# Attention row pass run 30 steps ahead of the column pass, with maxima turned in six transposes and three shared row-score slots

## What was changed

One loop over `c` from -30 to 143 replaces the loop over groups. At each `c` TensorE does column step `c` (if it is at least 0) and row step `c + 30` (if it is below 144), half by half in turn. Maxima are laid out padded to 32 columns a head, so that six transposes turn all four heads at once; VectorE copies the result once into `maxrow`, and four DMAs on the sync queue place it in `stackQ`. Row scores, turned maxima, sums and spreads take turns in three banks (5, 6, 7), by a numbering computed ahead. Column scores go half by half through banks 2 to 4, and the exponential is taken half by half. The products with the values come 16 matmuls at a time every second step. The first projections use five banks.

```diff
+LEAD = 30
-SUM_STEP, SPREAD_STEP = 2, 14
+SUM_STEP, SPREAD_STEP = 7, 12
+def max_step(c):
+    r = c + LEAD
+    return r // 24 - 1 if r % 24 == 1 and 24 < r <= STEPS + 1 else None
...
# SyncE
+            def load_maxima(G):
+                k = slot["max", G]
+                sp.wait_ge(row_free[k % 3], k // 3 + 1)
+                for s in range(4):
+                    load(stackQ[SK:SK + 3, G % 3, s], maxrow[32 * s:32 * s + 3], ld_max)
             for G in range(B * AG):
                 store_split(G)
-                if G >= 1:
+                if 1 <= G < 4:
                     load_stacks(G - 1)
-            load_stacks(B * AG - 1)
+            load_maxima(0)
+            load_maxima(1)
+            for G in range(3, B * AG):
+                load_stacks(G)
+                load_maxima(G - 1)
+            load_maxima(B * AG - 1)
...
# VectorE
             def max_rows(G):
-                for s in range(4):
-                    dve.wait_ge(m_T, 4 * G + s + 1)
-                    v.tensor_copy(stackQ[SK:SK + 3, G % 3, s], ps[SK:SK + 3, MAX_BANK[s]].bitcast(BF16)[:, 0:S]).then_inc(m_sb, 1)
+                k = slot["max", G]
+                dve.wait_ge(m_T, G + 1)
+                if G >= 1:
+                    dve.wait_ge(ld_max, 64 * G)
+                v.tensor_copy(maxrow[:], ps[:, 5 + k % 3].bitcast(BF16)[:, 0:S]).then_inc(row_free[k % 3], 1)
+            for c in range(-LEAD, STEPS):
+                r = c + LEAD
+                if r < STEPS:
+                    row_max(r, 0)
+                    row_max(r, 1)
+                    if r < 18:
+                        projected(18 + r)
+                    if r % 24 == 23:
+                        max_parts(r // 24)
+                if max_step(c) is not None:
+                    max_rows(max_step(c))
+                if c >= 24 and c % 24 == SUM_STEP:
+                    invert(c // 24 - 1)
...
# ScalarE
+            for u in range(STEPS):
+                if u >= NPB:
+                    act.wait_ge(pv_done, (u - NPB) // 4 + 1)
+                for half in range(2):
+                    act.wait_ge(st_ps, 2 * u + half + 1)
+                    sc_.activation(pbuf[:, u % NPB, half * HALF:(half + 1) * HALF], ps[:, 2 + (2 * u + half) % 3, 0:HALF],
+                                   ACT.Exp).then_inc(p_sb, 1)
+                if u >= 24 and u % 24 == 3:
+                    values_out(u // 24 - 1)
+                if u >= 24 and u % 24 in (SPREAD_STEP + 1, SPREAD_STEP + 2):
+                    spread(u // 24 - 1, u % 24 - SPREAD_STEP - 1)
...
# TensorE
+            def column_scores(u, half):
+                G, n = u // 24, u % 24
+                if n == 0 and half == 0:
+                    pe.wait_ge(ld_max, 64 * (G + 1))
+                k = 2 * u + half
+                if k >= 3:
+                    pe.wait_ge(p_sb, k - 2)
+                scores(stackK, stackQ, G, n // 4, n % 4, half, SK + 3, ps[:, 2 + k % 3, 0:HALF]).then_inc(st_ps, 1)
+            def max_rows(G):
+                pe.wait_ge(m_parts, G + 1)
+                bank = bank_for(slot["max", G])
+                for qi in range(TB):
+                    last = tr(ps[:, bank].bitcast(BF16)[:, qi * P:(qi + 1) * P],
+                              mxp[:, 4 * qi:4 * qi + 4].rearrange("p a b -> p (a b)"), identb[:])
+                last.then_inc(m_T, 1)
+            for c in range(-LEAD, STEPS):
+                r = c + LEAD
+                if c == 0:
+                    pe.wait_ge(qkv_sb, 36)
+                for half in range(2):
+                    if c >= 0:
+                        column_scores(c, half)
+                    if r < STEPS:
+                        row_scores(r, half)
+                if r < 18:
+                    project(18 + r)
+                if max_step(c) is not None:
+                    max_rows(max_step(c))
+                if c >= 24 and c % 24 == SUM_STEP:
+                    sums(c // 24 - 1)
+                if c >= 24 and c % 24 in (SPREAD_STEP, SPREAD_STEP + 1):
+                    spread(c // 24 - 1, c % 24 - SPREAD_STEP)
+                if c >= 4 and c % 2 == 1:
+                    values(c // 4 - 1, c % 4 // 2)
+            for half in range(2):
+                values(STEPS // 4 - 1, half)
             sums(B * AG - 1)
```

More of the change, by code:

```diff
@@ L53 @@
 NPB = 8
-MAX_BANK = (6, 7, 4, 5)
-SUM_STEP, SPREAD_STEP = 2, 14
+STEPS = 24 * B * AG
+LEAD = 30
+SUM_STEP, SPREAD_STEP = 7, 12
 NEG = -1.0e30
@@ L80, in ln_chunks, with score_slots @@
     return (2, 0, 1) if k == 0 else (0, 1, 2)
+def max_step(c):
+    r = c + LEAD
+    return r // 24 - 1 if r % 24 == 1 and 24 < r <= STEPS + 1 else None
+def score_slots():
+    slot = {}
+    for c in range(-LEAD, STEPS):
+        r, G = c + LEAD, c // 24 - 1
+        for half in range(2 if r < STEPS else 0):
+            slot["row", r, half] = len(slot)
+        if max_step(c) is not None:
+            slot["max", max_step(c)] = len(slot)
+        if G >= 0 and c % 24 == SUM_STEP:
+            slot["sum", G] = len(slot)
+        if G >= 0 and c % 24 in (SPREAD_STEP, SPREAD_STEP + 1):
+            slot["spread", G, c % 24 - SPREAD_STEP] = len(slot)
+    for name in (("sum", B * AG - 1), ("spread", B * AG - 1, 0), ("spread", B * AG - 1, 1)):
+        slot[name] = len(slot)
+    return slot
 def build(nc, a, out):
@@ L254, in build @@
         mxr = sb("mxr", [P, 24])
-        mxp = sb("mxp", [P, 24, 4], BF16)
+        mxp = sb("mxp", [P, 24, 32], BF16)
+        maxrow = sb("maxrow", [P, S], BF16)
+        slot = score_slots()
         split_rows = nc.dram_tensor("split_rows", [B * AG, 2, 3, P, S], BF16, kind="Internal").ap()
@@ L312, in build @@
         pv_done = sem("pv_done")
-        qkv_ps, qkv_sb, s_ps, s_max, m_T, m_sb, m_parts, st_ps, p_sb, o_sb, r_ps, r_sb, r_inv, r_wide, rT_ps, o_n, pr_ps, h_att = map(
-            sem, "qkv_ps qkv_sb s_ps s_max m_T m_sb m_parts st_ps p_sb o_sb r_ps r_sb r_inv r_wide rT_ps o_n pr_ps h_att".split())
+        qkv_ps, qkv_sb, s_ps, m_T, m_parts, st_ps, p_sb, o_sb, r_ps, r_wide, rT_ps, o_n, pr_ps, h_att = map(
+            sem, "qkv_ps qkv_sb s_ps m_T m_parts st_ps p_sb o_sb r_ps r_wide rT_ps o_n pr_ps h_att".split())
+        row_free = [sem(f"row_free_{i}") for i in range(3)]
+        ld_max = sem("ld_max")
         part1, part2, part3, ones_k = map(sem, "part1 part2 part3 ones_k".split())
@@ L442, in load_stacks @@
                 if G >= 3:
-                    sp.wait_ge(st_ps, 24 * (G - 2))
+                    sp.wait_ge(st_ps, 48 * (G - 2))
                 for w, stack in enumerate((stackQ, stackK)):
@@ L447, in load_stacks @@
                              split_rows[G, w, pair[w]].rearrange("(s r) n -> r s n", s=4)[0:AD], ld_stack[G % 3])
+            def load_maxima(G):
[3 more added lines that the diff above has]
+                    load(stackQ[SK:SK + 3, G % 3, s], maxrow[32 * s:32 * s + 3], ld_max)
             for G in range(B * AG):
                 store_split(G)
-                if G >= 1:
+                if 1 <= G < 4:
                     load_stacks(G - 1)
-            load_stacks(B * AG - 1)
-            sp.wait_ge(st_ps, 24 * B * AG)
+            load_maxima(0)
[4 more added lines that the diff above has]
+            load_maxima(B * AG - 1)
+            sp.wait_ge(st_ps, 2 * STEPS)
             for k in range(2):
@@ L565, in _ @@
                     for G in range(B * AG):
-                        pool.wait_ge(r_inv, G + 1)
+                        k = slot["sum", G]
+                        pool.wait_ge(row_free[k % 3], k // 3 + 1)
                         if G >= 1:
@@ L572, in _ @@
                         w = oT[:, G % AG, (G // AG) * S:(G // AG + 1) * S]
-                        pool.wait_ge(r_sb, 2 * (G + 1))
+                        for half in range(2):
+                            k = slot["spread", G, half]
+                            pool.wait_ge(row_free[k % 3], k // 3 + 1)
                         g.tensor_tensor(w, w, rec, ALU.mult).then_inc(o_n, 1)
@@ L958, in _ @@
             normalise(2, 2)
+            v.memset(mxp[:], 0.0)
             v.tensor_copy(identb[:], ident[:]).then_inc(masks, 1)
@@ L972, in projected @@
                         dve.wait_ge(part3, n - 2)
-                    v.scalar_tensor_tensor(out=rest[:, n % 3], in0=ps[:, item % 6, 0:HALF],
+                    v.scalar_tensor_tensor(out=rest[:, n % 3], in0=ps[:, item % 5, 0:HALF],
                                            scalar=(1.0 if n % 2 else qscale[:, n // 4 % AG:n // 4 % AG + 1]),
@@ L977, in projected @@
                     dve.wait_ge(qkv_ps, item + 1)
-                    v.tensor_copy(va[:, b * TB + n - 12], ps[:, item % 6, 0:384]).then_inc(qkv_sb, 1)
+                    v.tensor_copy(va[:, b * TB + n - 12], ps[:, item % 5, 0:384]).then_inc(qkv_sb, 1)
             def invert(G):
+                k = slot["sum", G]
                 dve.wait_ge(r_ps, G + 1)
@@ L983, in invert, with row_max, max_parts @@
                     dve.wait_ge(r_wide, G - 1)
```

(107 more changed lines are left out.)

## What the kernel has to compute

```python
def attn(x, w_qkv, b_qkv, scale, w_proj, b_proj):
    b, n, c = x.shape                      # 2, 768, 192
    h = scale.shape[0]; d = c // h         # 12 heads of 16
    qkv = (x @ w_qkv + b_qkv).reshape(b, n, 3, h, d)
    q, k, v = qkv[:, :, 0], qkv[:, :, 1], qkv[:, :, 2]
    attn = jnp.einsum('bihd,bjhd->bhij', q, k) * scale[None, :, None, None]
    mask = jnp.zeros((n, n), dtype=bool).at[1:, 1:].set(jnp.eye(n - 1, dtype=bool))
    attn = jax.nn.softmax(jnp.where(mask[None, None], -jnp.inf, attn), axis=-1)
    out = jnp.einsum('bhij,bjhd->bihd', attn, v).reshape(b, n, c)
    return out @ w_proj + b_proj
```

## The kernel as it stood

| | before |
|---|---|
| time, median of 3 (range) | 1109.58 us (1107.36 to 1109.96) |
| the profiled execution | 1112.08 us, span 1110.2 us |
| TensorE busy | 944.3 us, 85% of the span |
| VectorE busy | 519.4 us, 47% |
| ScalarE busy | 303.3 us, 27% |
| GpSimd busy | 250.1 us, 23% |
| chain that ended last | PE 62%, DVE 14%, POOL 10%, issue 5%, DMA 4% |
| L1225, exponential of a 128x768 tile, x144 | 116.6 us busy, 810 ns each |
| L1569, product with the values, x1152 | 75.3 us busy |

### One profiled run, no edit

The page is one execution under the profiler, slowest core; times in us unless marked ns, Lnnn a source line. Parts: engine busy times, 40 slices in busy tenths (PEclk is TensorE's granted clock), DMA queues, the critical chain, the costliest instruction groups (busy, mean ns, idle before and its releaser), DMA issues.

```text
span 1110.2 us, 15221 instructions
## 1 busy us (share of the span) xinstructions
PE 944.3 (85%) x5646; PEld 643.8 (58%) x5647; DVE 519.4 (47%) x1222; ACT 303.3 (27%) x558; POOL 250.1 (23%) x246
## 2 busy tenths in 40 slices
PE   1676997995999999878689999999989937999994
PEld 1154665674777777554344554554462436999993
DVE  4988166120111111554478767767156991222221
ACT  0000443210222222223206445445623101112110
POOL 7761001053000000543200000000021202544532
PEclk9965698698999999888779899899899877999997
DMA  8400920011111110317900420300017002766651
GB/s 189 150 3 27 299 60 1 1 50 50 37 35 32 35 35 25 106 41 164 164 3 2 87 44 1 44 2 1 1 33 249 0 1 71 216 187 209 214 162 16
DMA packets 76277, 84.57 MB, mean 76 GB/s; under 512 B 12017, under 2 KB 67490, under 8 KB 76216
## 3 DMA queue, kind: packets, MB, share of 16 engines
q1 hardware_dynamic: 66616, 71.04, 23.6%
q0 software_dynamic: 9600, 12.69, 5.0%
HBM read 63.06 MB, written 20.64 MB: 75 GB/s over the span
## 4 chain that ended last, share of the span: by engine, by line
PE 62%; DVE 14%; POOL 10%; issue 5%; DMA 4%; ACT 2%; SPq 1%; DVEq 0%; ACTq 0%; POOLq 0%
PE ps L1534 10%; PE ps L1719 6%; PE ps L1449 5%; PE ps L1569 5%; PE ps L1736 5%; PE ps L1430 4%; PE ps L1431 4%; PE ps L1726 3%; POOL arena L519 3%; POOL arena L513 2%; DVE tidx L1038 2%; DVE tval L1037 2%; POOL sorted_x L544 2%; DVE arena L1040 2%; PE ps L1440 2%
## 5 line engine op out<-in xcount | busy, mean ns | idle before, releaser
L994 DVE TENSOR_REDUCE mxh<-ps 128x1 f32<-128x384 f32 x288 | 156.0, 556 | 45.6 <-PE ps L1537 26.5
L1534 PE MATMUL ps<-arena 96*128 96x384 bf16 (+1 forms) x576 | 153.8, 356 | 18.1 <-DVE mxh L994 11.3
L1225 ACT ACTIVATE arena<-ps 128x768 f32<-128x768 f32 x144 | 116.6, 810 | 106.0 <-PE ps L1534 76.1
L1534 PEld LDWEIGHTS ps<-arena 96*128 96x128 bf16 (+1 forms) x576 | 51.6, 104 | 94.5 <-DVE mxh L994 43.8
L924 DVE COPY arena<-ps 128x768 f32<-128x768 f32 x31 | 29.7, 958 | 160.3 <-PE ps L1440 160.3
L1569 PE MATMUL ps<-arena 128*32 128x192 f32 x1152 | 75.3, 346 | 0.6 <-ACT arena L1225 0.5
L1719 PE MATMUL ps<-arena 128*128 128x192 f32 x384 | 67.5, 334 | 1.3 <-ACT arena L1248 1.3
L609 POOL DMA_INDIRECT out<-arena,slot_id x32 | 46.1, 1441 | 97.9 <-DVE arena L1075 90.5
L1066 DVE TENSOR_TENSOR arena<-arena,ps 128x384 f32<-128x384 f32 x48 | 26.6, 554 | 87.7 <-ACT arena L1254 84.8
L1537 PE MATMUL ps<-negd,identb 128*128 128x128 bf16 x288 | 67.3, 234 | 0.0
L553 POOL DMA_INDIRECT arena<-sorted_y,slots x24 | 23.1, 961 | 196.4 <-DMA sorted_y<-arena 189.5
(11 more groups left out here) (306 smaller groups left out, 1571.4 us busy)
## 6 DMA issues: line engine op xcount, KB each, us to landing
arena<-in_expert_head SPq DMA_DIRECT2D x16, 768.0 KB, 4.4
arena<-in_expert_down SPq DMA_DIRECT2D x16, 576.0 KB, 7.2
split_rows<-arena SPq DMA_DIRECT2D x24, 288.0 KB, 4.7
arena<-split_rows SPq DMA_DIRECT2D x72, 96.0 KB, 4.2
arena<-in_expert_tail SPq DMA_DIRECT2D x16, 384.0 KB, 5.1
arena<-in_down SPq DMA_DIRECT2D x9, 576.0 KB
arena<-in_up SPq DMA_DIRECT2D x9, 384.0 KB
sorted_x<-zero SPq DMA_DIRECT2D x1, 2976.0 KB, 14.7
```

The costliest lines, as they stand in the source:

```text
L994: v.tensor_reduce(mxh[:, n, w % 2:w % 2 + 1], ps[:, 6 + w % 2, 0:HALF], AX.X, ALU.max).then_inc(s_max, 1)
L1225: sc_.activation(pbuf[:, u % NPB].rearrange("p (a b) -> p a b", a=2), ps[:, bank:bank + 2, 0:HALF], ACT.Exp).then_inc(p_sb, 1)
L1534: last = mm(o, x[0:rows, G % 3, s, i * P:(i + 1) * P], y[0:rows, G % 3, s, half * HALF:(half + 1) * HALF], start=True, stop=not diag)
```

## Expected

TensorE was taken to bound the double steps, with the gain between groups; 8, 152, 10, 2 and 34 us gave 206 us against 234, a saving of 28, taken as 27, so 1082 us, range 1068 to 1098.

## Measured

Change in run time: -2.3%.

| | before | after |
|---|---|---|
| time, median | 1109.77 us | 1083.76 us |
| ratio to before, 95% interval | | 0.9767 (0.974 to 0.9793) |
| span of the profiled execution | 1110.2 us | 1083.6 us |
| TensorE busy | 944.3 us | 910.9 us |
| VectorE busy | 519.4 us | 496.4 us |

The time is 1083.76 us, 26 us less, close to the forecast of 1082. The terms of that forecast have to be looked at one by one.

A forecast was written before the change was run, and what follows sets the result against it.

The forecast's parts named there:

- TensorE sets the pace of the double steps: Column and row step together: TensorE is the limit, 1.33 us a step; VectorE needs 1.11 us and has slack.
- the gap between 24 steps and a group: Between groups: 40.2 us a group against 32.0 us for 24 steps, so 8.2 us a group where the gain lies.
- the lead takes the maxima off the path: In the double steps: TensorE meets six transposes instead of 24, sums and spreads in the stream, without having to stop.
- its strongest way to a slower time: Placing the maxima: four DMAs in turn, 17 us against 6.7 us, 10 us wait in six groups, 1143 us; slower 0.04.
- the third row bank: In the double steps: by itself it gives little, since VectorE has slack there.
- the grouping of the products: Products with the values in double steps: no term for grouping; the step stays at 1.33 us.
- The sum: From 579 us to the last values: 234 us before, 206 us after, a saving of 28 us, of which 27 taken.
- the 114 double steps: Column and row steps together in the new order: 114 at 1.33 us, 152 us.
- 10 us of transposes, sums and spreads: Among the double steps: transposes, four sums and their spreads cost about 10 us.
- 2 us of slow clock: In the new order: some slow steps while the clock rises, 2 us.
- The six row steps ahead: Before the double steps: six more row steps alone at 1.11 us, with the split of the maxima 8 us.
- the 30 column steps alone with the last sums: At the end: 30 column steps alone, pitch 0.95 us at full clock, with a sum and spread, 34 us.

## Looking back

### Why the prediction came out right, and which of its steps did not

The time was forecast at 1082 us and measured at 1083.8. The main cause of the gain is that the border between two groups, with its transposes, copies and sums in a row, is taken apart and spread among the double steps, and that TensorE now keeps its upper clock, where it had lost it once in each group. With the products with the values put back to 8 in every step, as in the kernel before, a group with its sums took 36.42 us at a granted clock of 1.00, where it took 41.12 us at 0.92 before the change: 4.7 us less. The second cause is shorter double steps: with 16 products in every second step a group takes 34.68 us, 1.7 us less again (TensorE is busy 2.5 us less and idle 0.8 us more).

Of the 4.7 us, 18 transposes fewer are about 1.0 (1.50 to 0.51 us) and less idle time 0.5 (1.77 to 1.27 us). The clock is 3.3 by its mean (0.08 x 41.12), but this is an upper bound: it holds only where TensorE alone sets the pace. An estimate from the parts of the slow stretch gives 2.4: sums in 2.09 us for 1.47, almost three double steps without products in 1.49 us each (663.73 to 665.22) for 1.05 to 1.12 at the upper clock, where TensorE waits for VectorE's maxima (585.25 to 587.42, in the first group), and 0.6 us in the first products and the scores behind them.

That TensorE does not wait for the maxima, and a third slot for whatever shares the row banks, are both needed: without either the time is back at 1110 us or above.

**Right in the main: TensorE sets the pace of the double steps, and the gain lies in the gap between 24 steps and a group.** The forecast read 32.0 us for 24 steps from a stretch that holds 22 of them, the products at the group's end and transposes; the pitch in the timeline, 1.34 us, gives 32.2. So the gap was 8.9 us a group (41.12 - 32.2). It is now 5.4 us (34.68 - 24 x 1.22), where the forecast had about 2.5 (12 us over 114 steps). How the gap arose shows in three stretches of the kernel before, by engine and clock: the border with its transposes and first steps, the sums, the rest of the group.

```profile
656.00:661.40 5.40, 4.47 (x57) 2.60 (x48) 4.54 (x13) 2.42 (x3) 0.00 (x0) 1.00 1.05 163
...
661.40:668.00 6.60, 6.60 (x37) 4.29 (x37) 3.06 (x7) 2.28 (x3) 0.82 (x1) 0.56 0.24 32
...
668.00:697.00 29.00, 28.16 (x297) 13.06 (x293) 21.93 (x40) 16.45 (x22) 1.81 (x1) 0.98 0.02 5
```

The sums and a double step without products, both at the lower clock (timeline of TensorE, kernel before):

```profile
661.40 2.09 PE L1580 MATMUL ps<-arena 128*128 128x4 f32 x12 [0.32 <-DVE mxh L994]
...
663.73 0.85 PE L1534 MATMUL ps<-arena 99*128 99x384 bf16 x2
...
665.22 0.85 PE L1534 MATMUL ps<-arena 99*128 99x384 bf16 x2
```

At the border TensorE is idle 0.9 of 5.4 us, for the split of the maxima, VectorE's copies and its row maxima; then, without any idle time, it works 6.6 us at 0.56 of the clock, mostly at the lower of its two levels (1.2 of 2.4 GHz). So beside the 0.9 us of idle time stand up to 2.9 us of lost clock right behind (0.44 x 6.6). In the changed kernel the same sums stand between double steps and take 1.47 us at the full clock, where they took 2.09. The Trainium skill, in "TensorE: Matmul & The Clock Gate", section "Loop structure matters more than you think", says that the loop nest decides whether the matmuls keep the upper clock; this trace agrees, 0.92 for 1.00 over a group.

**Right: the lead takes the maxima off the path.** With the lead cut from 30 to 26 steps and nothing else changed, TensorE waited 3.9 us in a group for the DMA of the maxima, the clock fell to 0.92, and the time was 1116.0 us, 32 us over the changed kernel and more than before the change. The forecast named this DMA as its strongest way to a slower time, 17 us for four placements against five steps of 6.7 us. The steps between the transposes and the first use are four, 5.6 us in a later group (645.6 to 651.2), but the four placements land together in less than that: with a lead of 30 there is a wait of 1.3 us in the first group and none in the others. The four small transfers took 0.64 us each to issue, and 4.2 us from the end of the copy (580.64) to TensorE's first use (584.80). The Trainium skill, in "DMA: Bandwidth & Descriptors", section "Rules for kernel authors", says to issue a DMA early and wait for it late, so that its fixed cost overlaps with compute; these two runs agree, 3.9 us of wait a group with no double step between the transposes and the first use, and with four between a wait in the first group alone.

**Misjudged: the third row bank.** The forecast said that it gives little by itself and its sum has no term for it. No run added the bank alone to the kernel before, so what it gives by itself is not shown. The reason given looked at the double steps alone, where VectorE needs 1.11 of 1.33 us, and there it holds: with products by 8 the step takes 1.34 us with two banks and with three. But the rest of the change needs the bank, because sums, spreads and turned maxima take their turns in the same banks as the row scores. With two slots and all the rest of the change the time was 1110.1 us, and with products by 8 as well 1111.3 us: none of the gain is left. TensorE then, with products by 8, waits 3.3 us a group for slots instead of 1.1, 1 us twice for ScalarE's copy of the spread sums, and the clock falls to 0.96. From two slots to three the time falls from 1111.3 to 1092.7 us with products by 8 (about 16 us by the ratios to before, 1.0002 and 0.9862) and from 1110.1 to 1083.8 us with products by 16.

**Left out: the grouping of the products.** The forecast kept the pitch at 1.33 us. Products by 16 every second step make it 1.22 us, and with products by 8 instead the time was 1092.7 us, 9 us more. It needs the third bank: in the kernel before, with two banks, the same grouping changed the time by a ratio of 0.998 (0.996 to 1.0001), and a pair of steps took 2.71 us. TensorE unhindered runs four row halves at a stretch in 1.66 us (662.69 to 664.35 in the changed kernel), for which VectorE needs 2.2 us. So the grouping alone gives nothing that stands clear of the noise, and cutting the lead to 26 or taking a slot away loses the whole gain.

**The sum was right by luck: its errors cancel.** From the first set of maxima on the forecast had 234 us before the change and 206 after it. It took 813 us for the end of the last values; these end at 810.9 (809.34 + 1.51), and 813.3 is the end of the last sums. Up to the last sums it took 234.0 us before and 206.8 after (578.0 to 784.8). For the 114 double steps with what stands between them the forecast had 152 us of steps, 10 us of transposes, sums and spreads and 2 us of slow clock, 164 us; measured are 162.2 us (584.8 to 747.0). But the steps, by their pitch, are about 139 us (114 x 1.22), 13 less, and the rest is about 23 us, nearly twice the 12 us forecast: the waits for ScalarE's spread copy, 1.5 us a group, were not counted, and about 6 us of the first double steps ran at the lower clock (584.8 to 590.9, 1.49 us each). The six row steps ahead took 6.8 us for 8, the 30 column steps alone with the last sums 37.8 us for 34 (747.0 to 784.8).

What stays open: why the clock falls after the short stops of the kernel before, and not after the waits of 0.9 and 0.6 us for the spread that are left in the changed one. The runs show when it fell, not what decides it; TensorE's idle time in a group does not, since it is 2.03 us now and was 1.77. Nor do the runs say which part of the old border brought the clock down: the change took away 18 transposes and the wait for VectorE's copies, and it also moved the sums from the third step of a group to the eighth. Cutting the lead alone, which puts a wait of 3.9 us back, brought the lower clock back; no run put the transposes or the sums back alone.

### To carry to other kernels

Price a border between stages by the granted clock in the stretch behind it as well as by TensorE's idle time: here the lost clock cost more than twice the idle time (an estimated 2.4 us for 0.9). When several small jobs share the buffers of a pipeline, count the free buffers at the step where a small job holds one, not in the steady step; without the buffer that seemed spare in the steady step, nothing was left of the gain. And put products of another data type into fewer, longer runs, if the engine that frees the buffers can follow.

### What the runs showed of the hardware that was not expected

A run of fp32 products between bf16 matmuls has a price of its own: 8 of them took 0.46 us to the start of the next bf16 matmul (616.70 to 617.16), 16 took 0.79 us (661.90 to 662.69), so 8 more cost 0.33 us and the run itself about 0.13 us, besides some 0.1 us in which TensorE starts the first of them later than it would start a bf16 matmul (0.26 us from the last score matmul at 616.44 to the product at 616.70, 0.16 us from the one at 616.22 to the bf16 matmul behind it). One run fewer in two steps is then worth some 0.23 us, and two steps took 2.44 us for 2.68.

In the kernel before, the clock fell after a border at which TensorE was never idle for more than 0.3 us at once: it did 24 transposes and the scores of two steps, with three waits of 0.2 to 0.3 us, and then the sums began, and the 6.6 us from there had a granted clock of 0.56. In the changed kernel it kept the full clock through waits of 0.9 and 0.6 us that stand between double steps.
